# Conditional residual stack on eight cores: another order for the first hidden layer, the modulations and the context's low halves

## The chip, the cores and the metric

The kernel runs on all 8 NeuronCores of one Trainium2 chip. Every core computes half of the tokens of one batch row; no core talks to another. The metric is the device time in microseconds (us) of the slowest core, so whatever the slowest core does sets the number. The engines are named as the profile names them: PE (TensorE, matmuls), DVE (VectorE), ACT (ScalarE), POOL (GpSimd) and SP (SyncE, which issues DMAs).

## The reference, cut to what matters

Four layers with residuals follow each other on `x` (4 rows, 1024 tokens, 512 features). The change touches only the front of the first one:

```python
ctx = causal_ema(x, tau_ctx)                      # a scan over tokens
gate_in = jnp.concatenate([x, ctx], axis=-1)
wg = jax.nn.sigmoid(jnp.einsum('btc,ec->bte', gate_in, Wg) + bg)
gated = x * wg
h1 = jax.nn.gelu(jnp.einsum('btc,hc->bth', x, Wn1) + bn1, approximate=False)
mod = 0.5 + jax.nn.sigmoid(jnp.einsum('bth,dh->btd', h1, Wn2) + bn2)
traces = jax.vmap(lambda tau, m: causal_ema(gated * m[..., None], tau))(tau_raws, jnp.moveaxis(mod, -1, 0))
blend_w = jax.nn.softmax(blend, axis=0)
temporal = jnp.einsum('dbtc,dc->btc', traces, blend_w)
gate = jax.nn.sigmoid(jnp.einsum('btc,ec->bte', temporal, Wtemp) + btemp)
soma = jax.nn.gelu(jnp.einsum('btc,ec->bte', x, Wsoma) + bsoma, approximate=False)
out = jnp.einsum('btc,ec->bte', soma * gate, Wout)
# layer norm, then: a 512x512 product by subject, a Laplacian, and three MLPs of 2048 hidden
```

## The kernel before, in words

**Number format.** Every fp32 operand of a product is split in two fp32r tiles, a high half (`..._hi`, written by an ACT copy) and a low half (`..._lo`, the difference, written by a subtraction on DVE or POOL). A product is three matmuls into one PSUM bank: `three_passes`, lines 167 to 169.

**Tiling.** The 512 features are `K` = 4 chunks of 128 partitions; a core owns 512 tokens. It also reads the 512 tokens before its own (the prefix, `x_prefix`) because the scans carry state from it. `xo` are its own tokens, `xp` the prefix.

**The opening stage, in each engine's own order.** The order is written out by hand, one program per engine, and engines meet only at semaphores.

- PE: 48 matmuls of the gate's `x` part (lines 1601 to 1607) into banks 0 to 3; `h1_product(0)` (own tokens, bank 4) and `h1_product(1)` (prefix, bank 6), 12 matmuls each; four modulations `MODS` = 0, 1, 3, 2 (three matmuls each, banks 4, 5, 7, 6); then `own_context(j)`, the gate's context part of the own tokens, 12 matmuls for each of the four output columns j; then twelve small matmuls (lines 1643 to 1645), whose first one this text uses as the mark for the end of the stage on PE. After it come the gates of the prefix (lines 1653 to 1663), the soma product, with sums over the prefix in it (`carry_sums`, line 1679), and the row product (lines 1738 and 1739).
- ACT: high halves of the prefix, a load of the Gelu table, high halves of the context weights (`context_weights_hi`, line 526), high halves of the own context (`own_context_hi`, line 522), two Gelus for each `h1_part` (517 and 518), a load of the Sigmoid table, four sigmoids of the modulations (575), `sigmoid_wg(0)` (541), and then four additions of one half (580) that hand the modulations to DVE. After those: high halves of the prefix context (530).
- DVE: four scans over the prefix (`prefix_context`), four over the own tokens (`context`, both line 1024), with the low half of `h1` (line 1076) ahead of the last; `ctx_edge` (1089 to 1094); four low halves of the own context (`context_lo`, 1086); the low half of the other `h1`. Then the main loop over k: four multiplications (1211) and four scans (1228) for each chunk; at its end the sums over the prefix are turned into start states, and line 1154 releases PE's row product (`sums_done`).
- POOL: low halves of the own tokens and of the prefix (825, 828), of the context weights (831), a chain of tiny powers (838 to 852), low halves of the prefix context (835), and then one summation after another of the scans' results (`blend`, 816), with weights' low halves (777) between them.

**What sets the end of the stage.** `blend(k)` on POOL and the four scans of DVE feed each other. DVE's last of these steps, the start states, waits for POOL's `blend(3)`; PE's row product waits for those states.

Of the kernel before, what the change touches and what calls it, by code (L numbers as in the profile page):

```python
# [34 lines left out]
D = 4  # L35
# [118 lines left out]
def f(ap):  # L154
    return ap.bitcast(F32)
# [21 lines left out]
def program(nc, ctx, d, out):  # L177
# [9 lines left out]
    def col(name, n=0):  # L187
        at = COLS[name][0] + n
        return small[:, at:at + 1]
# [303 lines left out]
    def _(act):  # L493
        steps = [0]

        def act_chain(ins):
            steps[0] += 1
            ins.then_inc(act_step, 1)

        def act_settled():  # L500
            act.wait_ge(act_step, steps[0])

        def load_table(function, n):
            act.activation(unread[:, n:n + 1], half[:, :], function)
# [6 lines left out]
        def h1_part(i):  # L511
            act.wait_ge(h1_group, i + 1)
            if i:
                act.wait_ge(h1_lo_done, i)
            else:
                act.wait_ge(wn1_done, 1)
            act.activation(h1, psum[:, H1_BANK[i], :], ACT.Gelu, bias=col("bn1"))
            act.activation(h1_hi[i], psum[:, H1_BANK[i], :], ACT.Gelu, bias=col("bn1")).then_inc(h1_hi_done, 1)

        def own_context_hi(k):  # L520
            act.wait_ge(co_done, k + 1)
            act.activation(co_hi[:, k, 0:NT], ctx_o[:, k, 0:NT], ACT.Copy).then_inc(co_hi_done, 1)
# [14 lines left out]
        def sigmoid_wg(j):  # L537
            act.wait_ge(wg_group, j + 1)
            if j >= 2:
                act.wait_ge(gated_used, j - 1)  # L540
            act.activation(gated[:, j % 2, :], psum[:, j, :], ACT.Sigmoid, bias=col("bg", j))\
               .then_inc(sig_done, 1)
# [18 lines left out]
        for k in range(K):  # L561
            act.activation(xp_hi[:, k, 0:NT], x_prefix[:, k, 0:NT], ACT.Copy).then_inc(xp_hi_done, 1)
        load_table(ACT.Gelu, 0)
        for k in range(K):
            context_weights_hi(k)
        for k in range(K - 1):
            own_context_hi(k)
        h1_part(0)
        own_context_hi(K - 1)
        h1_part(1)  # L570
        load_table(ACT.Sigmoid, 1)

        for i, n in enumerate(MODS):
            act.wait_ge(mod_group, i + 1)
            act_chain(act.activation(psum[:, MOD_BANK[n], :], psum[:, MOD_BANK[n], :], ACT.Sigmoid, bias=col("bn2", n)))
        sigmoid_wg(0)
        act_settled()
        act.wait_ge(bg_split, 1)
        for n in (D - 1,) + tuple(range(D - 1)):
# [388 lines left out]
    def _(dve):  # L968
# [105 lines left out]
        def h1_part(i):  # L1074
            dve.wait_ge(h1_hi_done, i + 1)
            dve.tensor_tensor(h1_lo[i], h1, f(h1_hi[i]), ALU.subtract).then_inc(h1_lo_done, 1)

        for k in range(K):
            dve.wait_ge(xo_loaded[k], 16)
            if k == K - 1:  # L1080
                h1_part(0)
            context(ctx_o[:, k, 0:NT], x[:, k, OWN], k, ctx_start[:, k:k + 1]).then_inc(co_done, 1)

        def context_lo(k):
            dve.wait_ge(co_hi_done, k + 1)
            dve.tensor_tensor(co_lo[:, k, 0:NT], ctx_o[:, k, 0:NT], f(co_hi[:, k, 0:NT]), ALU.subtract).then_inc(co_lo_done, 1)

        dve.wait_ge(co_done, K)
        chain(dve.scalar_tensor_tensor(out=ctx_edge[:, :], in0=ctx_o[:, :, LAST], scalar=alpha[:, 0:1],
# [2 lines left out]
        chain(dve.tensor_scalar(ctx_edge[:, :], ctx_edge[:, :], is_first, None, ALU.mult))  # L1092
        settled()
        dve.tensor_tensor(ctx_p[:, :, LAST], ctx_start[:, :], ctx_edge[:, :], ALU.add).then_inc(edge_context, 1)
        for k in range(K):
            context_lo(k)
        extra_tokens()
        h1_part(1)
# [468 lines left out]
    def _(pe):  # L1567
# [16 lines left out]
        def h1_product(i):  # L1584
            hi, lo, c = ((xo_hi, xo_lo, OWN), (xp_hi, xp_lo, PRE))[i]
            for k in range(K):
                last = three_passes(pe, psum[:, H1_BANK[i], :], wn1_hi[:, cols_of(k)], wn1_lo[:, cols_of(k)], hi[:, k, c], lo[:, k, c],
                                    k == 0, k == K - 1)
            last.then_inc(h1_group, 1)
# [18 lines left out]

        pe.wait_ge(wn1_done, 1)
        h1_product(0)  # L1610
        pe.wait_ge(xp_lo_done, K)
        h1_product(1)

        pe.wait_ge(wn2_done, 1)
        pe.wait_ge(h1_lo_done, 1)
        for n in MODS:
            if MOD_BANK[n] == H1_BANK[1]:
                pe.wait_ge(h1_hi_done, 2)
            if MOD_BANK[n] == STATE_BANK:
                pe.wait_ge(edge_context, 1)  # L1620
            three_passes(pe, psum[:, MOD_BANK[n], :], wn2_hi[:, cols_of(n)], wn2_lo[:, cols_of(n)], h1_hi[0], h1_lo[0],
                         True, True).then_inc(mod_group, 1)

        w_c, w_c_lo = w(WGC)

        def own_context(j):
            for k in range(K):
                if j == 0:
                    pe.wait_ge(wgc_lo_done, k + 1)
                    pe.wait_ge(co_lo_done, k + 1)  # L1630
                last = three_passes(pe, psum[:, j, :], w_c[:, k, cols_of(j)], w_c_lo[:, k, cols_of(j)], co_hi[:, k, PRE], co_lo[:, k, PRE],
                                    False, k == K - 1)
            last.then_inc(wg_group, 1)

        for j in range(K):
            own_context(j)

        pe.wait_ge(h1_lo_done, 2)
        pe.wait_ge(sig_done, 1 + MOD_PRE_BANK)
# [379 lines left out]
```

## Time and profile before

| | us |
|---|---|
| three timed runs | 416.05, 416.16, 417.79; median 416.16 |
| the profiled execution | 418.13 |
| its span on the slowest core (core 7) | 416.1 |
| spans of the eight cores | 409.2 to 416.1 |
| PE busy on core 7 | 403.2 (97%) |
| DVE / ACT / POOL busy on core 7 | 304.2 / 155.2 / 112.5 |

The profiled execution was 2.0 us longer than its span, and 2.0 us above the median of the timed runs. "Busy" counts time in which an instruction of the engine ran. The granted clock is given as a share of 2.4 GHz: 1.00 is full, 0.50 is 1.2 GHz. Times in the rows count from the span's start of the core they belong to.

### The profile page before, as it was taken

What the parts mean: (1) busy time and instruction counts of PE and PEld (TensorE: products, weight loads), DVE (VectorE), ACT (ScalarE), POOL (GpSimd) and SP (SyncE); (2) the same over time, 40 slices, a digit from 0 to 9 for tenths busy, and PEclk for the clock granted to TensorE, in tenths of its full rate; (3) what the DMA queues carried; (4) which work ended last, traced back from release to release, by engine and by line L of the source; (5) the groups of instructions that cost most, each with busy time, mean ns of one, the idle gap of its engine ahead of it and who ended that gap; (6) DMA issues with size and microseconds to landing.
All of it is one profiled execution on the core that took longest, in us unless ns stands there. A gap on an engine that the chain in (4) does not pass through costs nothing.

```text
span 416.1 us, 5158 instructions; the slowest of 8 cores (409.2 to 416.1 us)
## 1 busy us (share of the span) xinstructions
PE 403.2 (97%) x2012; PEld 338.5 (81%) x2012; DVE 304.2 (73%) x474; ACT 155.2 (37%) x230; POOL 112.5 (27%) x122
## 2 busy tenths in 40 slices
PE   6979999999999899999999999999999999999997
PEld 6857877999989788888888888888888888888886
DVE  6289998872698989667484836884775746988965
ACT  3278563449775135050412424050505242230400
POOL 1395999978286900000000000000000000100000
PEclk9899999979999989999999999999999999999999
DMA  6943102212100025231322322351213122342002
GB/s 160 299 184 138 66 2 101 102 37 91 78 0 2 0 102 191 76 96 52 106 89 101 102 101 101 106 198 69 103 43 136 56 101 102 116 187 102 0 2 101
DMA packets 7947, 39.51 MB, mean 95 GB/s; under 512 B 1138, under 2 KB 1522, under 8 KB 3828
## 3 DMA queue, kind: packets, MB, share of 16 engines
q1 hardware_dynamic: 6532, 29.74, 21.1%
q0 software_dynamic: 1392, 9.44, 6.3%
q8 instruction: 16, 0.26, 0.2%
q14 instruction: 7, 0.06, 0.0%
HBM read 38.14 MB, written 1.05 MB: 94 GB/s over the span
## 4 chain that ended last, share of the span: by engine, by line
PE 85%; DVE 7%; DMA 3%; ACT 1%; SPq 1%; POOL 1%; issue 1%; DVEq 0%
PE psum L167 26%; PE psum L168 25%; PE psum L169 25%; DMA x_prefix<-in_xp 3%; DVE a_lo L1364 2%; DVE soma L1024 1%; DVE temporal L1024 1%; PE psum L1655 1%; PE psum L1656 1%; PE psum L1663 1%; PE psum L1662 1%; PE psum L1661 1%; PE psum L1657 1%; PE psum L1679 1%; POOL w_lo L777 1%
## 5 line engine op out<-in xcount | busy, mean ns | idle before, releaser
L167 PE MATMUL psum<-a_hi,w_hi 128*128 128x512 f32 (+4 forms) x556 | 204.1, 367 | 3.0 <-DVE a_lo L1364 2.1
L168 PE MATMUL psum<-a_lo,w_hi 128*128 128x512 f32 (+4 forms) x556 | 202.6, 364 | 0.0
L169 PE MATMUL psum<-a_hi,w_lo 128*128 128x512 f32 (+4 forms) x556 | 202.0, 363 | 0.0
L167 PEld LDWEIGHTS psum<-a_hi,w_hi 128*128 128x128 f32 x556 | 106.6, 192 | 21.3 <-DVE a_lo L1364 2.6
L169 PEld LDWEIGHTS psum<-a_hi,w_lo 128*128 128x128 f32 x556 | 106.6, 192 | 16.8
L168 PEld LDWEIGHTS psum<-a_lo,w_hi 128*128 128x128 f32 x556 | 106.6, 192 | 16.5
L747 ACT ACTIVATE a_hi<-psum 128x512 fp32r<-128x512 f32 x48 | 28.4, 599 | 139.5 <-PE psum L169 139.4
L1391 DVE SCALAR_TENSOR_TENSOR a_lo<-psum,a_hi 128x512 fp32r<-128x512 f32 x48 | 32.7, 689 | 59.1 <-ACT a_hi L747 59.0
L509 ACT ACTIVATE w_hi<-raw 128x2048 fp32r<-128x2048 f32 x27 | 51.6, 1910 | 14.2 <-DMA raw<-in_wi,row_at 7.7
L798 POOL DMA_INDIRECT raw<-in_wi,row_at x4 | 3.9, 973 | 166.2 <-DVE x_prefix L1405 166.2
L1396 DVE TENSOR_TENSOR w_lo<-raw,w_hi 128x2048 fp32r<-128x2048 f32 x21 | 47.9, 2281 | 0.0
L1405 DVE SCALAR_TENSOR_TENSOR x_prefix<-raw,hid_h,x_prefix 128x512 f32<-128x512 f32 x45 | 33.8, 752 | 2.5
L777 POOL TENSOR_TENSOR w_lo<-raw,w_hi 128x512 fp32r<-128x512 f32 (+2 forms) x19 | 29.7, 1594 | 9.8 <-DVE w_hi L1306 8.1
L1405 DVE SCALAR_TENSOR_TENSOR x_prefix<-raw,trace,x_prefix 128x512 f32<-128x512 f32 x36 | 27.0, 749 | 0.9
L798 POOL DMA_INDIRECT raw<-in_wo,row_at x4 | 3.7, 936 | 47.4 <-DVE x_prefix L1405 47.4
L1414 DVE STREAM_TRANSPOSE x<-x_prefix 128x512 f32<-128x512 f32 x16 | 11.3, 705 | 0.2
L1418 DVE TENSOR_REDUCE folded<-x 128x16 f32<-128x512 f32 x16 | 11.0, 686 | 0.6
L1364 DVE TENSOR_TENSOR a_lo<-trace,a_hi 128x254 fp32r<-128x254 f32 (+1 forms) x8 | 8.8, 1142 | 2.0 <-ACT a_hi L705 2.0
L1228 DVE TENSOR_TENSOR_SCAN trace<-psum,trace 128x512 f32<-128x512 f32 x8 | 9.1, 1197 | 0.0
L1228 DVE TENSOR_TENSOR_SCAN x_prefix<-psum,x_prefix 128x512 f32<-128x512 f32 x8 | 9.1, 1195 | 0.0
L1281 DVE TENSOR_TENSOR psum<-psum,soma 128x260 f32<-128x260 f32 (+1 forms) x8 | 3.3, 432 | 7.7 <-ACT psum L653 7.7
L1405 DVE SCALAR_TENSOR_TENSOR x_prefix<-raw,head_e,x_prefix 128x512 f32<-128x512 f32 x11 | 8.3, 751 | 0.5
(260 smaller groups left out, 438.0 us busy)
## 6 DMA issues: line engine op xcount, KB each, us to landing
raw<-in_swi SPq DMA_DIRECT2D x8, 1024.0 KB, 4.8
raw<-in_swo SPq DMA_DIRECT2D x8, 1024.0 KB, 4.9
raw<-in_g SPq DMA_DIRECT2D x3, 1024.0 KB, 5.0
raw<-in_wg SPq DMA_DIRECT2D x2, 512.0 KB, 7.6
x<-in_xo SPq DMA_DIRECT2D x4, 256.0 KB, 7.8
x_prefix<-in_xp SPq DMA_DIRECT2D x1, 1024.0 KB, 13.4
raw<-in_wg SPq DMA_DIRECT2D x1, 1024.0 KB, 13.9
raw<-in_wsoma SPq DMA_DIRECT2D x1, 1024.0 KB, 14.1
```

The lines of the kernel that those rows point to most:

```text
L167: pe.matmul(out, w_hi, x_hi, start=start, stop=False)
L168: pe.matmul(out, w_hi, x_lo, start=False, stop=False)
L169: return pe.matmul(out, w_lo, x_hi, start=False, stop=stop)
L509: act.activation(w(n)[0][:], raw_of(n)[:], ACT.Copy).then_inc(w_hi_done, 1)
L747: act.activation(h_hi[u % 2][:, c, OWN], psum[:, hidden_bank(u, c), :], ACT.Relu)\
L777: ins = pool.tensor_tensor(w(n)[1][:, chunks], raw_of(n)[:, chunks], f(w(n)[0][:, chunks]), ALU.subtract)
L1228: ins = dve.tensor_tensor_scan(tr[:, n, 0:NT], decay[:, 1 + n:2 + n].to_broadcast([P, NT]), tr[:, n, 0:NT], 0.0, ALU.mult, ALU.add)
L1364: dve.tensor_tensor(x3_lo[:, k, c], x3[:, k, c], f(x3_hi[:, k, c]), ALU.subtract).then_inc(x3_lo_done, 1)
L1391: dve.scalar_tensor_tensor(out=h_lo[u % 2][:, c, OWN], in0=psum[:, hidden_bank(u, c), :], scalar=0.0, in1=f(h_hi[u % 2][:, c, OWN]), op0=A ...
L1396: dve.tensor_tensor(w(n)[1][:], raw_of(n)[:], f(w(n)[0][:]), ALU.subtract).then_inc(mlp_w_lo_done, 1)
L1405: ins = dve.scalar_tensor_tensor(out=dst, in0=rows_of[:, k, :], scalar=scalars(k), in1=dst, op0=ALU.mult, op1=ALU.add)
L1414: chain(dve.transpose(turned, rows))
```

## The change

Nothing is computed differently; instructions change places on four engines.

- ACT takes up `h1_part(0)` in front of the context weights' high halves, `h1_part(1)` behind the first high half of the own context, and two of the four modulation sigmoids behind `sigmoid_wg(0)`.
- DVE makes the low half of the own `h1` ahead of its second own scan (before: ahead of its fourth), and the low halves of context chunks 0 and 1 ahead of the third and the fourth scan (before: behind all of them).
- PE waits for the prefix's low halves chunk by chunk in `h1_product(1)`, runs two modulations in front of the own context part and two behind its columns 0 and 1, and takes these two columns together, chunk by chunk.

```diff
@@ ACT
         load_table(ACT.Gelu, 0)
+        h1_part(0)
         for k in range(K):
             context_weights_hi(k)
-        for k in range(K - 1):
+        own_context_hi(0)
+        h1_part(1)
+        for k in range(1, K):
             own_context_hi(k)
-        h1_part(0)
-        own_context_hi(K - 1)
-        h1_part(1)
         load_table(ACT.Sigmoid, 1)
...
+        modulation(0)
+        modulation(1)
         sigmoid_wg(0)
+        modulation(2)
+        modulation(3)
         act_settled()
@@ DVE
+        for k in range(K):
+            dve.wait_ge(xo_loaded[k], 16)
+            if k == 1:
+                h1_part(0)
+            if k >= 2:
+                context_lo(k - 2)
+            context(ctx_o[:, k, 0:NT], x[:, k, OWN], k, ctx_start[:, k:k + 1]).then_inc(co_done, 1)
...
-        for k in range(K):
+        for k in range(2, K):
             context_lo(k)
@@ PE
             for k in range(K):
+                if i:
+                    pe.wait_ge(xp_lo_done, k + 1)
...
-        pe.wait_ge(xp_lo_done, K)
         h1_product(1)
...
+        modulations(MODS[0:2])
...
-        def own_context(j):
+        def own_context(columns):
             for k in range(K):
-                if j == 0:
+                if columns[0] == 0:
                     pe.wait_ge(wgc_lo_done, k + 1)
                     pe.wait_ge(co_lo_done, k + 1)
...
-        for j in range(K):
-            own_context(j)
+        own_context((0, 1))
+        modulations(MODS[2:D])
+        for j in range(2, K):
+            own_context((j,))
```

Two places show what this does to the engines' order. First ACT, behind its load of the Gelu table, before; `misc` and `w_hi` of lines 517 and 518 are the two Gelus of `h1`, `w_hi<-raw` the context weights, `a_hi<-soma` the own context (which lives in the tile `soma`):

```order
L526 ACTIVATE w_hi<-raw 128x512 x4
L522 ACTIVATE a_hi<-soma 128x512 x3
L517 ACTIVATE misc<-psum,small 128x512
L518 ACTIVATE w_hi<-psum,small 128x512
L522 ACTIVATE a_hi<-soma 128x512
L517 ACTIVATE misc<-psum,small 128x512
L518 ACTIVATE w_hi<-psum,small 128x512
L504 ACT_TABLE_LOAD
```

and now:

```order
L517 ACTIVATE misc<-psum,small 128x512
L518 ACTIVATE w_hi<-psum,small 128x512
L526 ACTIVATE w_hi<-raw 128x512 x4
L522 ACTIVATE a_hi<-soma 128x512
L517 ACTIVATE misc<-psum,small 128x512
L518 ACTIVATE w_hi<-psum,small 128x512
L522 ACTIVATE a_hi<-soma 128x512 x3
L504 ACT_TABLE_LOAD
```

The first pair of Gelus, which waits for PE's `h1_product(0)`, now stands in front of the weights and of every context chunk; three context chunks, which stood ahead of it, now stand behind the second pair.

Second DVE, from the end of its prefix scans on, before; line 1024 on `soma` is an own scan, line 1076 a low half of `h1`, line 1086 a low half of the own context:

```order
L1072 TENSOR_SCALAR psum<-temporal,small 128x4
L1024 SCALAR_TENSOR_TENSOR soma<-psum,x 128x512 x3
L1076 TENSOR_TENSOR w_lo<-misc,w_hi 128x512
L1024 SCALAR_TENSOR_TENSOR soma<-psum,x 128x512
L1089 SCALAR_TENSOR_TENSOR ctx_edge<-soma,alpha,x_prefix 128x4
L1092 TENSOR_SCALAR ctx_edge<-ctx_edge,small 128x4
L1094 TENSOR_TENSOR temporal<-psum,ctx_edge 128x4
L1086 TENSOR_TENSOR a_lo<-soma,a_hi 128x512 x4
```

and now (the lines' numbers have moved on by 6 or 8):

```order
L1078 TENSOR_SCALAR psum<-temporal,small 128x4
L1030 SCALAR_TENSOR_TENSOR soma<-psum,x 128x512
L1082 TENSOR_TENSOR w_lo<-misc,w_hi 128x512
L1030 SCALAR_TENSOR_TENSOR soma<-psum,x 128x512
L1086 TENSOR_TENSOR a_lo<-soma,a_hi 128x512
L1030 SCALAR_TENSOR_TENSOR soma<-psum,x 128x512
L1086 TENSOR_TENSOR a_lo<-soma,a_hi 128x512
L1030 SCALAR_TENSOR_TENSOR soma<-psum,x 128x512
L1097 SCALAR_TENSOR_TENSOR ctx_edge<-soma,alpha,x_prefix 128x4
L1100 TENSOR_SCALAR ctx_edge<-ctx_edge,small 128x4
L1102 TENSOR_TENSOR temporal<-psum,ctx_edge 128x4
L1086 TENSOR_TENSOR a_lo<-soma,a_hi 128x512 x2
```

The low half of `h1` has moved in front of three of the four own scans (before: of one), and the third and the fourth scan each have a context low half, and with it ACT's high half of the same chunk, in front of them.

## Rows read from the trace of the kernel before

**Rows 1.** Spans and granted clock of the cores: us from first to last instruction.

```profile
core 3: 414.9 us, clock 0.987
core 5: 412.3 us, clock 0.992
core 7: 416.1 us, clock 0.983
```

**Rows 2.** Timeline of PE, core 7: start, us, engine line op tiles, idle before and releaser.

```profile
25.05 0.40 PE L169 MATMUL psum<-a_hi,w_lo 128*128 128x512 f32 x1
25.98 0.50 PE L167 MATMUL psum<-a_hi,w_hi 128*128 128x512 f32 x1 [0.54 <-POOL a_lo L828]
31.57 0.47 PE L167 MATMUL psum<-w_hi 128*128 128x512 f32 x1 [2.55 <-DVE w_lo L1076]
33.41 0.50 PE L167 MATMUL psum<-w_hi 128*128 128x512 f32 x1 [0.21 <-DVE temporal L1094]
46.45 0.17 PE L1643 MATMUL psum<-w_hi 128*128 128x4 f32 x1
77.14 0.96 PE L1679 MATMUL psum<-weights,soma 128*128 128x16 f32 x8
90.56 0.39 PE L1738 MATMUL psum<-w_hi,a_hi 128*128 128x512 f32 x1
```

**Rows 3.** Timeline of ACT, core 7.

```profile
23.78 2.18 ACT L526 ACTIVATE w_hi<-raw 128x512 fp32r<-128x512 f32 x4
29.25 0.67 ACT L517 ACTIVATE misc<-psum,small 128x512 f32<-128x512 f32 x1
38.88 0.68 ACT L580 ACTIVATE misc<-psum,half 128x512 f32<-128x512 f32 x1
```

**Rows 4.** Timeline of POOL, core 7, and its busy time in one stretch.

```profile
25.89 4.99 POOL L831 TENSOR_TENSOR w_lo<-raw,w_hi 128x512 fp32r<-128x512 f32 x4
79.02 1.29 POOL L866 TENSOR_TENSOR a_lo<-temporal,a_hi 128x512 fp32r<-128x512 f32 x1 [0.74 <-ACT a_hi L597]
41.90:83.90 42.00, 42.00 (x221) 35.07 (x220) 38.33 (x48) 20.29 (x34) 39.95 (x33) 0.97 0.17 64
```

**Rows 5.** Timeline of DVE, core 7.

```profile
74.20 0.68 DVE L1121 TENSOR_TENSOR soma<-psum,soma 128x512 f32<-128x512 f32 x1
79.59 1.26 DVE L1245 TENSOR_TENSOR x_prefix<-x_prefix 128x512 f32<-128x512 f32 x1
83.95 0.77 DVE L1249 TENSOR_TENSOR temporal<-temporal,x_prefix 128x512 f32<-128x512 f32 x1 [2.50 <-POOL temporal L816]
87.00 0.17 DVE L1154 TENSOR_TENSOR a_hi<-start_state,a_hi 128x16 fp32r<-128x16 f32 x1
```

**Rows 6.** Timelines of PE and ACT, core 5.

```profile
27.91 0.39 PE L169 MATMUL psum<-a_hi,w_lo 128*128 128x512 f32 x1
86.47 0.39 PE L1738 MATMUL psum<-w_hi,a_hi 128*128 128x512 f32 x1
28.34 0.69 ACT L517 ACTIVATE misc<-psum,small 128x512 f32<-128x512 f32 x1 [1.26 <-PE psum L169]
37.86 0.68 ACT L580 ACTIVATE misc<-psum,half 128x512 f32<-128x512 f32 x1
```

**Rows 7.** Timeline of DVE, core 5.

```profile
22.77 3.65 DVE L1024 TENSOR_TENSOR_SCAN soma<-psum,x 128x512 f32<-128x512 f32 x3
31.63 0.23 DVE L1089 SCALAR_TENSOR_TENSOR ctx_edge<-soma,alpha,x_prefix 128x4 f32<-128x4 f32 x1
32.24 2.49 DVE L1086 TENSOR_TENSOR a_lo<-soma,a_hi 128x512 fp32r<-128x512 f32 x4
85.93 0.17 DVE L1154 TENSOR_TENSOR a_hi<-start_state,a_hi 128x16 fp32r<-128x16 f32 x1
```

**Rows 8.** Busy time by stretch, core 7: PE, PEld, DVE, ACT, POOL, PEclk, DMA.

```profile
82.00:84.00 2.00, 2.00 (x11) 2.00 (x11) 0.05 (x1) 0.25 (x2) 1.85 (x4) 0.50 0.00 0
147.00:150.00 3.00, 2.97 (x16) 2.67 (x15) 2.44 (x6) 0.73 (x2) 0.00 (x0) 0.57 0.02 5
```

More of the change, by code:

```diff
@@ L563, in _, with modulation @@
         load_table(ACT.Gelu, 0)
+        h1_part(0)
         for k in range(K):
             context_weights_hi(k)
-        for k in range(K - 1):
+        own_context_hi(0)
+        h1_part(1)
+        for k in range(1, K):
             own_context_hi(k)
-        h1_part(0)
-        own_context_hi(K - 1)
-        h1_part(1)
         load_table(ACT.Sigmoid, 1)
-        for i, n in enumerate(MODS):
+        def modulation(i):
+            n = MODS[i]
             act.wait_ge(mod_group, i + 1)
             act_chain(act.activation(psum[:, MOD_BANK[n], :], psum[:, MOD_BANK[n], :], ACT.Sigmoid, bias=col("bn2", n)))
+        modulation(0)
+        modulation(1)
         sigmoid_wg(0)
+        modulation(2)
+        modulation(3)
         act_settled()
@@ L1076, in h1_part @@
             dve.tensor_tensor(h1_lo[i], h1, f(h1_hi[i]), ALU.subtract).then_inc(h1_lo_done, 1)
-        for k in range(K):
[L1079 to L1082, printed above, removed]
         def context_lo(k):
@@ L1094, in _ @@
         dve.tensor_tensor(ctx_p[:, :, LAST], ctx_start[:, :], ctx_edge[:, :], ALU.add).then_inc(edge_context, 1)
-        for k in range(K):
+        for k in range(2, K):
             context_lo(k)
@@ L1615, in _, with modulations @@
         pe.wait_ge(h1_lo_done, 1)
[L1616 to L1622, printed above, removed]
+        def modulations(order):
+            for n in order:
+                if MOD_BANK[n] == H1_BANK[1]:
+                    pe.wait_ge(h1_hi_done, 2)
+                if MOD_BANK[n] == STATE_BANK:
+                    pe.wait_ge(edge_context, 1)
+                three_passes(pe, psum[:, MOD_BANK[n], :], wn2_hi[:, cols_of(n)], wn2_lo[:, cols_of(n)], h1_hi[0], h1_lo[0],
+                             True, True).then_inc(mod_group, 1)
+        modulations(MODS[0:2])
         w_c, w_c_lo = w(WGC)
-        def own_context(j):
+        def own_context(columns):
             for k in range(K):
-                if j == 0:
+                if columns[0] == 0:
                     pe.wait_ge(wgc_lo_done, k + 1)
                     pe.wait_ge(co_lo_done, k + 1)
-                last = three_passes(pe, psum[:, j, :], w_c[:, k, cols_of(j)], w_c_lo[:, k, cols_of(j)], co_hi[:, k, PRE], co_lo[:, k, PRE],
-                                    False, k == K - 1)
-            last.then_inc(wg_group, 1)
-        for j in range(K):
-            own_context(j)
+                for j in columns:
+                    last = three_passes(pe, psum[:, j, :], w_c[:, k, cols_of(j)], w_c_lo[:, k, cols_of(j)], co_hi[:, k, PRE], co_lo[:, k, PRE],
+                                        False, k == K - 1)
+                    if k == K - 1:
+                        last.then_inc(wg_group, 1)
+        own_context((0, 1))
+        modulations(MODS[2:D])
+        for j in range(2, K):
+            own_context((j,))
         pe.wait_ge(h1_lo_done, 2)
```

## The prediction

> **What bounds the kernel now.** I read the spans of the cores first [rows 1]: they differ by several us, and only the last one counts. The opening stage has PE's only long wait before 140 us: on core 7 PE is idle 2.55 us in front of the modulations, for DVE's low half of `h1` [rows 2]. It is not PE's product that is late. That ends at 25.45 (25.05 + 0.40), but ACT takes the Gelu up only at 29.25 [rows 3]: in ACT's order it stands behind three context chunks, each of which waits for a scan. Two more waits, 0.54 and 0.21 us, stand beside it. This is what the change takes away.
>
> Then I looked for who is late next, up to the row product. From 41.90 to 83.90 POOL is busy 39.95 of 42.00 us [rows 4], a chain that starts when ACT gives it the prefix context. At its end DVE waits 2.50 us for POOL, and its start states are there at 87.17 (87.00 + 0.17) [rows 5]. PE asks for them at 90.56, but only because its clock was at half in between (0.50 at 82 to 84 us, [rows 8]): from its first carry sum to the row product core 7 takes 13.42 us [rows 2]. Core 5 shows the tie: states at 86.10 (85.93 + 0.17) [rows 7], row product at 86.47 [rows 6]. So after the opening, POOL and DVE set PE's pace to within 0.4 us on a core at full clock. What delays ACT's handing over of the modulations (line 580) and of the prefix context right behind it delays the end.
>
> Last, core 5 differs from core 7. Its `h1_product(0)` ends only at 28.30 (27.91 + 0.39) while its own scans run from 22.77 [rows 6, 7]. On core 7 ACT was late for PE, on core 5 it waited 1.26 us for it, with three context chunks already done.
>
> **The change, part by part.**
>
> Removed, on core 7: up to 2.55 + 0.54 + 0.21 = 3.3 us of PE's waits. Moved without cost: two modulations, the pairs of columns, and the order of the sums are the same matmuls. No DMA moves; SP's load of the tokens waits for the last context low half and slips with it, but the tile is first read behind the second chunk's scans of the main loop, which slip as far.
>
> Added: an order in which nothing of the own context is ready ahead of `h1`. From the end of `h1_product(0)` at time 0, all by durations of rows:
> - ACT's two Gelus: 1.26 (28.34 to 29.60 on core 5, the second 0.57 behind the first and as long, [rows 6]). DVE's low half of `h1` follows beside.
> - Four context weights' high halves: 2.18 [rows 3], then the first context high half 0.63: ready at about 3.9. Before, the weights ran ahead of it all, and three chunks too.
> - DVE: low half 0 (0.7), third scan (3.65 / 3 = 1.22, [rows 7]), low half 1 (0.7), fourth scan (1.22): ready at about 7.7 if nothing disturbs it. Before, the fourth scan came straight behind the low half of `h1`, and on core 5 the edge could start at 31.63 [rows 7], at 3.3 of this count.
> - The edge, 0.6 (31.63 to 32.24), and low halves 2 and 3, half of 2.49 [rows 7]: 9.6.
> - PE: 6 matmuls of chunk 2 start with its low half, then 6 of chunk 3 and 6 of the second modulations: 54 matmuls took 13.04 from 33.41 to 46.45 [rows 2], 0.24 each with their hand-overs, so 18 x 0.24 = 4.3 from 0.6 before that: 13.3. The last one's result is there 0.4 later (its length in [rows 2]), ACT's last sigmoid takes 0.68 as line 580 does, and line 580 can start at about 14.4. The first two sigmoids and the table load lie beside this.
>
> POOL now stands in DVE's way too. Its four low halves of the context weights take 1.25 us each (4.99 / 4, [rows 4]) and used to run beside scans, which read one SBUF tensor; now they wait for the weights' high halves and run beside the context low halves, which read two. What such a meeting costs is in two rows: DVE's sum of two SBUF tensors takes 1.26 us beside POOL's line 866 and ends 0.54 us behind POOL's end, and 0.77 without such a neighbour [rows 4, 5]. I take it that DVE gets in only between two of POOL's instructions. Low half 0 then waits some 0.5 us. Low half 1 comes just as POOL changes from one instruction to the next, since a scan and a POOL step are 1.22 and 1.25 long: it costs nothing or a whole 1.25. So line 580 starts 14.9 to 16.1 us behind the end of `h1_product(0)`.
>
> The Trainium skill says the same of the cause (GPSIMD Engine Reference, Specifications): GpSimd shares its SBUF interfaces with VectorE, and contends with instructions with two SBUF inputs. By that rule the upper end would hold, without it the lower end less 0.3; the rows above agree with it.
>
> On core 5 that is 28.30 + 14.9 to 16.1 = 43.2 to 44.4, where before it was 37.86: 5.3 to 6.5 us later. POOL's chain has no slack, so the start states come at 86.10 + 5.3 to 6.5 = 91.4 to 92.6; PE, which has two waits of a scan's length more than before and no more, has to wait for them: row product 4.9 to 6.1 later (against 86.47, [rows 6]). Behind it every PE wait is on work that PE's own products release, so core 5 ends at 412.3 + 4.9 to 6.1 = 417.2 to 418.4.
>
> On core 7: 25.45 + 14.9 to 16.1 = 40.4 to 41.6 against 38.88 [rows 3], 1.5 to 2.7 later. PE's mark (line 1643) comes 24 matmuls, 5.8 us, behind the second modulations: 25.45 + 13.8 to 15.0 + 5.8 = 45.0 to 46.2 against 46.45, 0.2 to 1.4 earlier. But the first carry sum needs the last gated prefix, which was there at 74.88 (74.20 + 0.68, [rows 5]) and is now at 76.4 to 77.6: PE comes 0.8 us early to 0.5 late against 77.14. With the same half clock behind it core 7 ends at 415.3 to 416.6.
>
> So the last core is no longer one whose prefix landed late, but one whose own tokens did: 417.2 to 418.4, middle 417.8. I add 0.9 for the clock: each core now waits some 1.9 us for the start states, straight behind the sums that half of the cores already left at half clock; behind the 2.1 us wait at 145 us on core 7 it fell too (0.57, [rows 8]). A fall costs up to 1.7, and I take half. Span 418.7 against 416.1: +2.6. The profiled execution would be 420.7 instead of 418.13. It was 2.0 above the median of the timed runs, 416.16; I take the difference over: 418.8.
>
> **The rivals.**
>
> *Nothing in sum.* The runs that are timed may have all cores like core 7, the prefix late and the own product early. Then PE's gain is eaten in the carry sums, and the end moves by -0.8 to +0.5: 415.4 to 416.7. For it: core 7, and core 3 at 414.9, end last now [rows 1]. Against it: core 5 is only 3.8 us behind core 7, and gains nothing.
>
> *Faster.* If POOL and DVE's chain is not bound as I read it, because the low halves slip in beside POOL and the modulations' hand-over comes no later, PE's mark moves by 1.4 us (the better end above) to 3.3 (all waits gone and none new), and the end with it: 2.4 in the middle, 413.7 as a span, 413.8 on the median. For it: PE is the engine with 97% busy. Against it: the tie of 0.37 us on core 5; it is void once the hand-over slips by more than that.
>
> *Slower still, through the clock.* This is a mechanism of its own: PE now has waits of 0.7 to 1.5 us before three context chunks, then about 1.9 us before the row product. If the clock falls in both places on the last core, two falls of 1.7 us stand on top of the middle: 417.8 + 3.4 = 421.2 span, less 416.1, on the median: 421.3. Against it: core 7's wait of 2.55 us left its clock untouched.
>
> **How the numbers follow.** A measurement of this kernel can tell about 0.5%, 2.1 us, from no change: below 414.1 is faster, above 418.2 slower. My forecast (own-token core last, middle near 418.8, its own range 417.3 to 420.2) has 0.55; nothing in sum 0.22; faster 0.10; the clock twice 0.13. Slower by over 0.5%: 0.42 of the forecast's 0.55 and all 0.13, 0.55. Same: 0.13 + 0.22 + 0.03 of the faster case, whose poorer end lies inside the bound, 0.38. Faster: 0.07. The range 415.0 to 421.6 leaves out most of the faster case and the far ends.
>
> **What would show it.** Right: line 580's successor (586) 15 to 16 us behind the end of `h1_product(0)` on every core; on a core like 5, POOL's first prefix low half 5 to 6 us later; PE idle some 2 us before the row product, for DVE's start states; DVE's context low halves at 1.0 to 1.9 us instead of 0.65 beside POOL's weights. Wrong: PE reaching the row product with the states long there, POOL's chain starting no later, or the slowest core again one with an early own product and a shorter span.

## The result: 0.9% slower, and the trace of the changed kernel

| | before | changed |
|---|---|---|
| median, 12 executions each, us | 416.38 | 419.94 |
| lowest | 414.96 | 419.13 |
| ratio, 95% interval | | 1.0088 (1.0067 to 1.011) |
| profiled execution: span of the slowest core | 416.1 | 419.2 |
| PE busy on it | 403.2 | 405.3 |

In most comparisons some executions had one or more pairs of cores at a lower clock; ratios, and all medians from the experiments on, leave them out. Line numbers of ACT, DVE and PE are here those of the changed kernel: 586 is the former 580, 1082 and 1086 the low halves of `h1` and of the own context, 1102 the edge, 1162 the start states, 1658 PE's mark, 1694 the sums over the prefix, 1753 the row product.

The cores of the changed kernel, answering to [rows 1]:

```profile
core 3: 416.6 us, clock 0.984
core 4: 413.3 us, clock 0.992
core 5: 412.2 us, clock 0.996
core 7: 419.2 us, clock 0.975
```

ACT on core 7, answering to [rows 3]:

```profile
27.87 0.69 ACT L517 ACTIVATE misc<-psum,small 128x512 f32<-128x512 f32 x1 [6.08 <-PE psum L169]
29.03 2.19 ACT L526 ACTIVATE w_hi<-raw 128x512 fp32r<-128x512 f32 x4
42.48 0.69 ACT L586 ACTIVATE misc<-psum,half 128x512 f32<-128x512 f32 x1
```

The Gelu now waits 6.08 us for PE: ACT is there long before the product. All that follows it is what the change put there, and the hand-over (line 586) starts 14.61 us behind it. On the eight cores this distance is 14.57 to 14.63: it no longer depends on when the prefix lands. Before, the hand-over stood 18.6 to 18.8 us behind the start of the prefix scans on six cores, and 9.52 behind line 517 on core 5, whose own product was late [rows 6]. Core 3 of the kernel before is the exception, at 19.4: there the same wait as on core 7 was followed by half clock (PE's first matmul behind the wait, and the busy time by stretch right behind it: PE, PEld, DVE, ACT, POOL, PEclk, DMA):

```profile
31.66 0.47 PE L167 MATMUL psum<-w_hi 128*128 128x512 f32 x1 [2.55 <-DVE w_lo L1076]
32.00:34.00 2.00, 2.00 (x7) 1.55 (x6) 1.90 (x6) 1.25 (x3) 1.53 (x7) 0.54 0.00 0
```

So the wait that the change takes away cost one core of eight some 0.6 us more than its length.

DVE on core 7, answering to [rows 5]:

```profile
31.84 1.04 DVE L1086 TENSOR_TENSOR a_lo<-soma,a_hi 128x512 fp32r<-128x512 f32 x1 [0.71 <-ACT a_hi L522]
34.01 0.66 DVE L1086 TENSOR_TENSOR a_lo<-soma,a_hi 128x512 fp32r<-128x512 f32 x1
36.42 0.17 DVE L1102 TENSOR_TENSOR temporal<-psum,ctx_edge 128x4 f32<-128x4 f32 x1
36.50 1.28 DVE L1086 TENSOR_TENSOR a_lo<-soma,a_hi 128x512 fp32r<-128x512 f32 x2
87.51 0.77 DVE L1257 TENSOR_TENSOR temporal<-temporal,x_prefix 128x512 f32<-128x512 f32 x1 [2.50 <-POOL temporal L822]
90.54 0.18 DVE L1162 TENSOR_TENSOR a_hi<-start_state,a_hi 128x16 fp32r<-128x16 f32 x1
```

Low half 0 takes 1.04 us beside POOL, low half 1 only 0.66. The second one did meet POOL as well, but there POOL paid, with 1.81 us for a step that took 1.28 two steps earlier:

```profile
33.99 1.81 POOL L837 TENSOR_TENSOR w_lo<-raw,w_hi 128x512 fp32r<-128x512 f32 x1
```

At the far end nothing has changed: DVE waits 2.50 us for POOL as before, and the start states begin 48.06 us behind the hand-over (90.54 - 42.48), where the kernel before had 48.12 (87.00 - 38.88, [rows 5, 3]).

PE on core 7, answering to [rows 2]:

```profile
33.03 0.47 PE L167 MATMUL psum<-a_hi,w_hi 128*128 128x512 f32 x1 [1.04 <-DVE a_lo L1086]
37.33 0.47 PE L167 MATMUL psum<-a_hi,w_hi 128*128 128x512 f32 x1 [0.89 <-DVE a_lo L1086]
47.17 0.17 PE L1658 MATMUL psum<-w_hi 128*128 128x4 f32 x1
77.94 0.39 PE L167 MATMUL psum<-a_hi,w_hi 128*128 128x260 f32 x1 [0.28 <-DVE x_prefix L1219]
78.63 1.04 PE L1694 MATMUL psum<-weights,soma 128*128 128x16 f32 x8
81.43 1.72 PE L1694 MATMUL psum<-weights,soma 128*128 128x16 f32 x8
93.72 0.39 PE L1753 MATMUL psum<-w_hi,a_hi 128*128 128x512 f32 x1
```

and the busy time by stretch, answering to [rows 8] (PE, PEld, DVE, ACT, POOL, PEclk, DMA):

```profile
76.00:80.00 4.00, 3.65 (x30) 3.26 (x29) 4.00 (x5) 0.00 (x0) 3.86 (x4) 1.00 0.28 96
84.00:88.00 4.00, 4.00 (x20) 4.00 (x20) 1.50 (x3) 1.81 (x3) 3.85 (x6) 0.50 0.00 0
88.00:92.00 4.00, 4.00 (x24) 4.00 (x23) 3.69 (x22) 2.18 (x6) 2.49 (x3) 0.60 0.03 1
```

The opening waits are down from 3.30 to 1.93 us, and PE still reaches its mark later. That is not the new order: up to the own product nothing changes on PE, and that product ends at 27.83 here and at 25.45 before. From its end to the mark PE takes 19.3 us instead of 21.0. There is a new short wait, 0.28 us at 77.94, for DVE's reading of the modulations; behind it the second half of the sums takes 1.72 us a group instead of 0.96, at half clock. From the first sum to the row product core 7 takes 15.09 us (93.72 - 78.63), before 13.42. Behind the row product both kernels take the same 325.5 us. So all of the 3.1 us of the two profiled executions lies ahead of it: mark +0.7, mark to first sum +0.8, first sum to row product +1.7.

### The profile page after: what moved, and what is told of

It is laid out like the page before. It is cut to its first block, busy times and chain, and to the rows that moved or that the text cites. A ratio compares the mean times of both kernels' runs of the same rounds, so it can differ in the third digit from the quotient of the medians.

```text
span 419.2 us, 5160 instructions; the slowest of 8 cores (411.4 to 419.2 us)
## 1 busy us (share of the span) xinstructions
PE 405.3 (97%) x2012; PEld 340.5 (81%) x2012; DVE 305.6 (73%) x474; ACT 154.9 (37%) x230; POOL 114.7 (27%) x122
## 3 DMA queue, kind: packets, MB, share of 16 engines
HBM read 38.14 MB, written 1.05 MB: 93 GB/s over the span
## 4 chain that ended last, share of the span: by engine, by line
PE 80%; DVE 8%; POOL 5%; ACT 3%; DMA 2%; issue 1%; SPq 0%; POOLq 0%; DVEq 0%; ACTq 0%
PE psum L167 25%; PE psum L168 25%; PE psum L169 24%; POOL w_lo L783 2%; DMA x<-in_xo 2%; POOL temporal L822 2%; DVE a_lo L1372 2%; PE psum L1694 1%; PE psum L1611 1%; PE psum L1614 1%; PE psum L1617 1%; DVE x_prefix L1219 1%; DVE trace L1236 1%; DVE trace L1219 1%; DVE a_lo L1399 1%
## 5 line engine op out<-in xcount | busy, mean ns | idle before, releaser
L168 PEld LDWEIGHTS psum<-a_lo,w_hi 128*128 128x128 f32 x556 | 106.8, 192 | 16.4
L1404 DVE TENSOR_TENSOR w_lo<-raw,w_hi 128x2048 fp32r<-128x2048 f32 x21 | 47.9, 2282 | 0.0
L1611 PE MATMUL psum<-a_hi,w_hi 128*128 128x512 f32 x16 | 5.3, 462 | 4.4 <-ACT a_hi L558 4.4
L603 ACT ACTIVATE a_hi<-temporal 128x512 fp32r<-128x512 f32 x4 | 2.5, 633 | 17.6 <-POOL temporal L822 15.1
```

What stands on the lines that cost most here:

```text
L168: pe.matmul(out, w_hi, x_lo, start=False, stop=False)
L1404: dve.tensor_tensor(w(n)[1][:], raw_of(n)[:], f(w(n)[0][:]), ALU.subtract).then_inc(mlp_w_lo_done, 1)
```

## The law of the stage, read over all cores

With S for the start of line 586 (580), the hand-over, eight cores of each kernel give:

- the start states come at S + 48.05 (47.9 to 48.2), in both kernels;
- the first sum over the prefix comes at the mark + 30.7 if nothing stops PE (all cores of before), else at S + 36.15 (all cores of the changed kernel, each with a wait of 0.2 to 0.3 us ahead of it);
- the row product comes 10.35 us behind the first sum at full clock, or 0.32 behind the start of the states, whichever is later. Where the clock falls it is more. In the kernel before it is 10.35 on four cores, 11.9 on two and 13.4 on two; in the changed kernel 12.15, 13.55 and 15.1, and no core is spared. On cores 4 to 6 the fall only fills the time until the states are there:

```profile
82.00:84.00 2.00, 2.00 (x11) 2.00 (x11) 0.33 (x1) 1.14 (x2) 2.00 (x5) 0.50 0.00 0
```

That row is core 4, on which the start states begin at 87.77 and the row product at 88.09.

The mean of S over the cores is 37.12 before and 39.88 in the changed kernel. The landings differ between the two executions. By the rule of before (the later of 18.7 behind the start of the prefix scans and 9.6 behind the end of the own product) the changed kernel's landings would give 36.4, an estimate from its eight cores; so the new order itself costs some 3.4 us of S. Two things are then to be tested: whether S alone carries the loss, and what the clock has to do with it.

## Experiments on what makes the hand-over late

**Two halves of the change.** PE's part alone, on the kernel before, with the order of ACT's four sigmoids that goes with it (cut to the order of PE's products):

```diff
-        for n in MODS: ... four modulations
+        modulations(MODS[0:2]); own_context((0, 1)); modulations(MODS[2:D])
```

> The kernel before with the change on PE alone (waits by chunk, two modulations behind columns 0 and 1, pairs of columns) and the order of ACT's four sigmoids that goes with it; ACT's Gelus and DVE stand as before. Rival (C), the second modulations behind 24 context matmuls are most of the loss: line 580 comes 3.3 us later against the start of the prefix scans (22.1 us behind it instead of 18.8), PE's mark within 0.5 us of before, time 418.5 to 420. Rival (E), the loss is ACT's and DVE's new order (h1 taken up ahead of the context): the time is that of before, 416.0 to 416.8.

Measured: 418.86 (9 executions), ratio 1.0073 (1.0044 to 1.0103). S came 21.8 to 22.6 us behind the start of the prefix scans, or 12.7 behind line 517 where that was late. On core 1:

```profile
28.30 0.69 ACT L517 ACTIVATE misc<-psum,small 128x512 f32<-128x512 f32 x1 [0.47 <-PE psum L169]
38.25 0.69 ACT L541 ACTIVATE gated<-psum,small 128x512 f32<-128x512 f32 x1 [2.21 <-PE psum L169]
41.01 0.69 ACT L586 ACTIVATE misc<-psum,half 128x512 f32<-128x512 f32 x1
```

ACT now waits 2.21 us for column 0 and then for the modulations behind 24 context matmuls. S is 3.0 to 3.8 later than by the rule of before. The ratio is near the 1.0088 of the whole change: here rival C held, and E, by which ACT's and DVE's new order is the whole loss, fell.

The other half, ACT's and DVE's new order with all modulations in front, on PE and on ACT (cut to PE's calls):

```diff
-        modulations(MODS[0:2]) ... modulations(MODS[2:D])
+        modulations(MODS)
```

> The changed kernel with all four modulations in front of the own context, on PE and on ACT. Rival (C): the two modulations behind columns 0 and 1 are what makes the hand-over late, so the changed kernel without them is faster, by up to 3 us (417 to 418). Theory (A): the third modulation waits for the context edge, 8.7 us behind the product's end, PE stands idle for it, column 0 ends only some 15.3 us behind the product's end; line 586 at 16.4 instead of 14.6, PE's mark 2.5 us later, time 421.7 to 422.4.

Measured: 423.77 (3 executions), ratio 1.0166 (1.0132 to 1.0199), against 1.0088 for the changed kernel. Rival C fell here: without the late modulations the kernel is slower. The direction of A held, the size did not: S came 18.4 to 19.8 behind line 517 instead of 16.4. PE stood 5.8 us idle for the edge, and then ran at half clock (core 0: 0.50 from 38 to 42 us), which I had not counted:

```profile
37.81 0.80 PE L167 MATMUL psum<-w_hi 128*128 128x512 f32 x1 [5.79 <-DVE temporal L1102]
```

So neither half is good alone. In DVE's new order the second modulations are well placed behind the context; in the old order they cost 3.0 to 3.8 us of S. The two halves do not add: by the ratios they cost some 3.0 and 6.9 us apart, and 3.7 together.

**The low halves between the scans.**

```diff
-            if k >= 2:
-                context_lo(k - 2)
...
-        for k in range(2, K):
+        for k in range(K):
             context_lo(k)
```

> The changed kernel with the context low halves 0 and 1 behind the scans again (the low half of h1 stays ahead of the second scan). Theory (A): scans end 1.9 us sooner, the edge is there at 6.3 us behind the product's end, low half 0 at 7.0, and PE's 24 matmuls of columns 0 and 1 then run through without a wait; line 586 at 15.0 to 15.5 instead of 14.6, so the time is 420.3 to 420.8. Rival (D): the low halves between the scans and their meeting with POOL are the cost; without them line 586 comes at 13.5 and the time is 418.5 to 419.

Measured: 423.9 and 424.5 (2 executions), against 416.8 for before; S at 17.5 to 18.6 behind line 517. Both expectations missed. PE on core 4:

```profile
37.40 0.77 PE L167 MATMUL psum<-a_hi,w_hi 128*128 128x512 f32 x1 [4.04 <-DVE a_lo L1086]
37.97 0.63 PE L168 MATMUL psum<-a_lo,w_hi 128*128 128x512 f32 x1
38.40 0.63 PE L169 MATMUL psum<-a_hi,w_lo 128*128 128x512 f32 x1
42.45 0.40 PE L167 MATMUL psum<-a_hi,w_hi 128*128 128x512 f32 x1
```

The matmuls stand 0.43 apart instead of 0.23 until 42.2. One wait of 4.04 us was followed by 4.8 us at half clock, eleven matmuls at 0.2 extra each. All eight cores have this wait and a fall behind it; on four (2, 3, 6 and 7) the fall is shorter, and S is 17.5 to 17.7 instead of 18.3 to 18.6. The changed kernel's waits of 1.04 and 0.89 were followed by no fall on any core. That is what the low halves between the scans are worth: 2.9 to 4.0 us of S.

**The weights' high halves.**

```diff
-        h1_part(0)
         for k in range(K):
             context_weights_hi(k)
+        h1_part(0)
```

> The changed kernel with the context weights' four high halves ahead of the first Gelu pair again. My theory (A): the time is set by ACT's hand-over of the modulations (line 586), which hangs on the end of h1_product(0) through ACT and DVE. Without the 2.2 us of weights in that chain the first context low half comes 2 us sooner, but DVE still has three scans, three low halves and the edge in its order, so low half 2 comes 1.2 us sooner: line 586 at 13.4 us behind the start of line 517 instead of 14.6, POOL's low halves of the weights beside DVE's idle time, time 418.3 to 419.0 against 419.9. Rival (B), the hand-over does not matter and the loss is PE's own order or the clock: line 586 moves as said, the time stays within 0.4 of 419.9.

Measured: 420.02 (4 executions), ratio 1.008 (1.0054 to 1.0107). S at 13.45 to 14.45 behind line 517, not 13.4 throughout, and the time did not move beyond the interval of the changed kernel. Five cores have S at 22.65 to 22.71 behind the start of the prefix scans: with the 2.2 us gone, POOL's low halves of the weights, which follow those of the prefix, run until 29.58 on core 1, and DVE's low half of `h1` beside them takes 1.73 us instead of 0.69. On core 3, which ends last in this profile (419.6), one more instruction of DVE (line 1219 at 75.47) takes 2.82 us beside POOL where the other seven cores show 1.6, and PE waits 1.49 instead of 0.28 us ahead of the sums. So taking the 2.2 us out of the chain did not bring the loss back; S moved by 0.2 to 1.2 us only, and the interval still reaches down to what theory A had for the time (418.3 to 419.0), so this run alone decides nothing between A and B.

**One column instead of two.**

```diff
-        own_context((0, 1))
+        own_context((0,))
```

> The changed kernel with only column 0 of the own context in front of the second two modulations, instead of columns 0 and 1. 12 matmuls less stand in front of them, but PE then waits longer for low halves 1 and 2. Theory (A): the last low half comes 9.9 us behind the product's end as before, three matmuls and six of the modulations follow, so line 586 starts at 13.0 instead of 14.6 and the start states 1.6 us sooner; PE's mark is 1.4 us later and PE becomes the bound, time 418.4 to 419.2 against 419.9. Theory (F), from the kernel with the low halves behind the scans, where one PE wait of 4.0 us was followed by matmuls at half clock: if the waits here, 1.0, 1.0 and 1.9 us, bring the clock down too, the gain is lost, 419.9 to 421.

Measured: 420.81 (6 executions, 417.7 to 422.3), ratio 1.0102 (1.0055 to 1.0149). In S both theories hold, on different cores; the time is that of F. Four cores have S at 13.19 to 13.21 behind line 517, as A said (13.0), and the other four at 15.2 to 15.7. The first two waits do not differ, 1.05 and 0.84 us. The third is 1.58 on a core of the first kind, and 1.59 on core 2, one of the second:

```profile
30.64 0.47 PE L167 MATMUL psum<-a_hi,w_hi 128*128 128x512 f32 x1 [1.04 <-DVE a_lo L1086]
32.42 0.47 PE L167 MATMUL psum<-a_hi,w_hi 128*128 128x512 f32 x1 [0.84 <-DVE a_lo L1086]
34.95 0.76 PE L167 MATMUL psum<-a_hi,w_hi 128*128 128x512 f32 x1 [1.59 <-DVE a_lo L1086]
```

Its first matmul behind the third wait takes 0.76 and the next twelve 0.63 each. On core 4, of the first kind, it took 0.47. On the other three cores of the second kind (1, 3 and 6) the half clock sets in already ahead of the third wait, which is then 1.00 to 1.37 us. In the profiled execution the two cores that end last (415.5) are of the second kind.

## Experiments on whether the hand-over carries the loss

**A later hand-over, nothing else.** On the kernel before, ahead of line 580:

```diff
+        for _ in range(3):      # 6 in the second run
+            act_chain(act.activation(last_mod[:, :], psum[:, MOD_BANK[D - 1], :], ACT.Identity, bias=half[:, 0:1]))
+            act_settled()
```

> The kernel before with three more additions of one half on ACT in front of line 580, each waited for, which write what line 580 then writes again: only the hand-over and what stands behind it on ACT comes later, by 3 times 0.7 = 2.1 us; PE's opening is untouched. The traces so far give the start states 48.0 us behind the hand-over in all kernels, and in the kernel before PE asks for them 0.4 us behind that, so theory (A) has 0.4 us of slack: start states 2.1 later, row product 1.7 later, time 418.1 to 419.5, the upper part if the clock falls on more cores. Rival (B), the hand-over is not on the path: 416.3 to 417.2.

> The same with six such additions: the hand-over 4.3 us later. Theory (A): undamped, so 2.1 to 2.2 us more than with three, 420.3 to 422.0. Rival (B): under 418. If a part of it is damped, the step from three to six is under 1.5 us.

Measured: with three, 416.97 (6 executions), ratio 0.9996 (0.9958 to 1.0033); with six, 423.14 (3 executions), ratio 1.0133 (1.0057 to 1.0209). Neither is what A said: 2.16 us cost nothing that can be told (-1.8 to +1.4 us), 4.3 us cost some 5.5, with an interval of 2.4 to 8.7. With three, the profile has four cores (2 to 5) without the lower clock, and they did lose 1.9 (row product 0.32 behind the start of the states, 1.9 to 2.0 later than their mark would have it). But the core that ends last in the kernel before has a fallen clock, and on it 3.56 us lie between the start of the states and PE's asking for them (90.56 - 87.00, [rows 2, 5]). There a delay of 2.16 can hide; that it did so in the timed executions is an argument so far, and the last two runs test it. With six, the first sum has to wait 1.6 to 1.7 us as well, and all eight cores fell to half clock inside the sums.

**The clock taken out.** The 32 matmuls of the sums over the prefix move only 16 columns each. Four times the columns, the same sums in more places (cut; DVE's reading of the sums is set to the wider spacing):

```diff
-                last = pe.matmul(psum[:, CARRY_BANK, j * WEIGHTS:(j + 1) * WEIGHTS], gated_prefix[...], weights[:, i, :],
+                last = pe.matmul(psum[:, CARRY_BANK, j * 4 * WEIGHTS:(j + 1) * 4 * WEIGHTS]..., gated_prefix[...],
+                                 weights[:, i, :].unsqueeze(1).to_broadcast([P, 4, WEIGHTS]),
```

> The changed kernel with wider carry sums: each of the 32 matmuls of the sums over the prefix takes its 16 columns four times over (64 columns, the same sums in more places), nothing else. In the profiles so far the granted clock of a core falls right behind these sums or inside them, and on every core of the changed kernel, where PE stood 0.3 us idle ahead of them; that made 12.2 to 15.1 us from the first sum to the row product against 10.35 on an unbroken core of before. Theory (H): the fall is brought on by the short wait and by how little these thin matmuls do together; with more columns in them the clock stays up, the row product comes 0.3 us behind the start states on all cores and the slowest core gains up to 2.9: 417.0 to 418.5. Rival (I): the wait alone brings it on, or the width does not matter: 419.5 to 420.3, or up to 0.8 more if a wide matmul takes longer than its 0.10 us. In both cases the hand-over stays 14.6 us behind line 517.

Measured: 418.41 (7 executions), ratio 1.006 (1.002 to 1.0099). By its interval this is not clear of the changed kernel's 1.0088; the trace tells more. S held (14.57 to 14.63). PE on core 7:

```profile
77.10 0.39 PE L167 MATMUL psum<-a_hi,w_hi 128*128 128x260 f32 x1 [0.29 <-DVE x_prefix L1219]
77.79 1.08 PE L1694 MATMUL psum<-weights,soma 128*128 128x64 f32 x8
80.37 1.00 PE L1694 MATMUL psum<-weights,soma 128*128 128x64 f32 x8
89.96 0.47 PE L1754 MATMUL psum<-w_hi,a_hi 128*128 128x512 f32 x1 [1.59 <-DVE a_hi L1162]
```

and the stretch behind the sums on the same core (PE, PEld, DVE, ACT, POOL, PEclk, DMA):

```profile
84.00:88.00 4.00, 4.00 (x36) 4.00 (x36) 1.45 (x3) 1.56 (x4) 3.85 (x5) 1.00 0.00 0
```

The same 0.29 us wait stands ahead of the sums, a group takes 1.00 instead of 0.96, and the clock stays at 1.00. The other seven cores read alike. What the half clock had covered is now seen: PE stands 1.58 to 1.66 us idle for the start states on every core. Theory H held: the wait alone does not bring the fall on.

**The same two with the clock out of the way.**

> The kernel before with the wider carry sums alone. Theory (H), from the two runs with them: the clock stays up between the carry sums and the row product on every core, so all cores take 10.35 to 10.7 us there; half of the cores of before took 1.5 to 3.1 more, its slowest core 3.1. The slowest core of a run gains 1 to 2: 414.3 to 415.3 where before has 415.9 to 416.8, ratio 0.996 to 0.998. Rival (J): the cores with the fall are by chance not those that end last, or the clock then falls elsewhere: ratio 0.999 to 1.001.

> The same with three more additions of one half ahead of line 580, so the hand-over is 2.16 us later. In late_handover the full-clock cores ended 1.9 us later and yet the time of the slowest core did not move. Theory (A with H): there the slowest cores had a fallen clock, and with it 3.2 to 3.7 us between the start states and PE's asking for them, which hid the delay. With no such falls the delay is paid by every core: 1.8 to 2.0 more than before_wide, ratio 1.001 to 1.003 to before. Rival (K): the delay of the hand-over is not paid, as late_handover's median says: within 0.5 of before_wide.

Measured, 12 executions each: before_wide 415.88, ratio 0.9975 (0.9957 to 0.9993); late_wide 417.60, ratio 1.0011 (0.9997 to 1.0025). The step between them is 1.7 us for 2.16 of delay; rival K, within 0.5, fell. late_wide's hand-over on core 2, its start states, and PE:

```profile
41.38 0.69 ACT L583 ACTIVATE misc<-psum,half 128x512 f32<-128x512 f32 x1
```

```profile
89.43 0.18 DVE L1157 TENSOR_TENSOR a_hi<-start_state,a_hi 128x16 fp32r<-128x16 f32 x1
```

```profile
89.75 0.47 PE L1742 MATMUL psum<-w_hi,a_hi 128*128 128x512 f32 x1 [1.66 <-DVE a_hi L1157]
```

48.05 again from the hand-over to the states, and 0.32 to the row product. On all eight cores the wait at the row product is 1.57 to 1.68. From the first sum to the row product they take 12.08 to 12.26 us, where all eight cores of before_wide take 10.35: of the 2.16 us, 1.7 to 1.9 are paid, and the rest is the slack. So the chain from the hand-over to the row product passes a delay on. Where it seemed to cost nothing, in late_handover, the clock is what differs: with the fall out of the way the same delay is paid.

With the wide sums on both sides, the change costs about what it cost without (1.006 against 0.9975; 1.0088 against 1), though these two ratios are from different comparisons and their intervals leave 0.3 to 1.4%. The wide sums gave the kernel before 1.0 us (0.25%) and the changed one some 1.2 (not clear of noise). As far as these intervals go, the clock behind the sums costs both kernels a like amount, and the difference between them is the hand-over.

**A better order.** The kernel before, ACT's order alone changed (and the prefix's low halves waited for by chunk):

```diff
-        for k in range(K - 1):
-            own_context_hi(k)
         h1_part(0)
-        own_context_hi(K - 1)
+        for k in range(K - 1):
+            own_context_hi(k)
         h1_part(1)
         load_table(ACT.Sigmoid, 1)
+        own_context_hi(K - 1)
```

> The kernel before with ACT's order alone changed in another way (and the prefix's low halves waited for by chunk): the weights' high halves stay first, the first Gelu pair comes ahead of the context chunks, the second pair and the Sigmoid table load ahead of the last chunk; DVE and PE stay as before. Theory (A): on a core whose prefix lands late the low half of h1 is there 1.9 to 2.2 us sooner, so the hand-over comes about 16.3 us behind the start of the prefix scans instead of 18.8 and PE's mark moves with it; on a core whose own product ends late nothing is lost (hand-over 9.2 to 9.5 behind it). The slowest core gains 1.5 to 2, time 414.5 to 415.8 against 416.4 to 416.9. Rival (G): the slowest core is as often one whose own tokens land late, and the time stays within 0.5 of before.

> The kernel before with ACT's Gelu pairs early (as in the run gelu_early) and the wider carry sums. There PE does not wait ahead of the sums, yet four of eight cores took 11.9 to 13.4 us from the first sum to the row product instead of 10.4. Theory (H): all cores take 10.4 to 10.6; the slowest core of a run gains about 1 to 1.5 us over gelu_early, time 413.3 to 414.6 against 415.3 there. Rival (I): 414.8 to 415.8.

Measured: gelu_early 415.27 (6 executions), ratio 0.9954 (0.992 to 0.9989); with the wide sums 414.49 (10 executions), ratio 0.9947 (0.9923 to 0.9971). Both are faster than both kernels of this document. Over both runs S came 9.15 to 9.2 behind line 517 on cores with a late own product, where before had 9.5, and 17.1 to 18.5 behind the prefix scans elsewhere, where before had 18.7. I had said 16.3: DVE's low half of `h1` meets POOL and takes 1.59 us on core 5, where 0.69 is its length alone. In gelu_wide the row product starts 0.32 behind the states on all cores, so POOL and DVE now bound the stage. The states come 48.4 to 48.6 behind S in these two runs (on one core at 48.05), not 48.05 as in the others; what takes the 0.4 us was not looked into. Whether the wide sums add to the early Gelus can't be told: the two intervals overlap.

## Why the prediction was right, and where its steps missed

- **Sign and range.** Slower by over 0.5% was the likeliest case at 0.55; the time, 419.94, lies inside 415.0 to 421.6 and 1.1 above the forecast of 418.8.
- **Count from the product to the hand-over.** 14.9 to 16.1 was predicted; 14.6 was measured on all cores, just below the range. The clean count of 14.4 was nearly all of it. Low half 0 paid 0.4 for POOL instead of 0.5; low half 1 paid nothing (0.66 on all cores), so the branch with 1.25 us did not occur. The Trainium skill (GPSIMD Engine Reference, Specifications) tells of contention of GpSimd with VectorE instructions of two SBUF inputs. The low half 0 beside POOL, 1.04 us instead of 0.66, agrees with it in kind.
- **The chain without slack.** Right: 48.1 before, 48.06 after, and late_wide shows the delay paid. The slack was taken as 0.4 us on core 5; PE's row product starts 0.32 behind the start of the states wherever it waits for them, and 0.54 on core 5, so it was some 0.2 there. Right too that the second modulations behind 24 context matmuls and the waits for low halves set S.
- **The slowest core.** Right: core 7 was last, with a Gelu that waits 6.08 us for its own product.
- **The step that failed: what PE does in the meantime.** I let PE come at full clock and wait 1.9 us for the states, with 0.9 for a possible fall. In the trace PE waits only on cores 4 to 6, for 0.04 to 0.14 us, behind a fall of their own; on the other five the states start 1.6 to 3.2 us before PE asks, which I had named as a sign against me. The sums' first wait, at the gated prefix, I had worked out for core 7 alone (36.0 behind the hand-over; 36.15 measured) and taken for harmless. It stands on all cores, and the clock falls behind it. On core 7 the term is 2.9 us (row product 3.18 behind the start of the states instead of 0.32), not 0.9. The price of a fall, up to 1.7, stood on no row and was too small as well: core 7 of the kernel before had already lost 3.1 (13.42 against core 5's 10.35). The 1.6 us wait that I had drawn is what after_wide shows.
- **Why the forecast was near all the same.** The hand-over term was too large (15.5 in the middle against 14.6, from a product that ended at 28.3 where the last one now ended at 27.8), the clock term too small by 2.0. Their sum came out within 0.5 us of the span. That the two misses cancelled is luck. The other half of the 1.1 us is the step from a profiled execution to the median: 2.0 was taken over from the kernel before, and 1.5 measured (421.42 - 419.94). Also I set a clean core of after against before's core 7, whose own fall (13.42 instead of 10.35) is as large. In the difference of the two kernels the clock is small, as far as the runs with wide sums can tell.
- **PE's order.** "Moved without cost" held for the opening (mark 19.3 us behind the product's end, 19.6 to 20.8 predicted), but pe_alone shows that the same move costs 3.0 to 3.8 us at the hand-over in the old order of ACT and DVE.
- **A reading.** The wait of 2.55 us is not PE's only long one before 140 us: on core 7 PE also waits 2.36 us ahead of the gate's first matmul (9.74). The change does not touch it, and nothing in the sum rests on it.

## What to carry to other kernels

Ask first which late event the next engines count from: here everything up to the row product stands at a fixed distance behind one ACT instruction, so an order that spares PE 1.4 us of waits and delays that instruction by 2.8 or more loses. Judge such a move with the order of the other engines in place: the two halves of this change cost 3.0 and 6.9 us apart and 3.7 together. And when a probe delay costs nothing, look whether the core that sets the time was slowed by something else at the same place before calling the path free.

## What the runs showed of the hardware that I had not expected

- The granted clock fell behind thin matmuls even without a wait. With 16 columns in each of the 32 sums, four of eight cores of before and all eight of the changed kernel went to half clock there; with 64 columns none of 32 cores in four kernels did, at 0.04 us more for eight matmuls. In before_wide that alone gave 0.25% (0.07 to 0.43).
- Idle time cost more than its length. In front of the own context a wait of 4.04 us was followed by 4.8 us at half clock, a loss of 2.2 more. In one_column two waits of 1.05 and 0.84 us, 0.9 us of matmuls apart, were followed by it on three cores of eight, and with a third of 1.59 on a fourth; the other four had the same three waits and no fall. In the changed kernel 1.04, 0.14 and 0.89 were followed by it on none of eight. The wait of 2.55 us in the kernel before was followed by it on core 3 and not on core 7. Where the border lies, these runs don't tell.
- Meeting POOL cost DVE up to a whole POOL step: the edge's first instruction, 0.23 us by itself, took 1.29 in lows_behind (core 4) and ended at 36.19, where POOL's last low half ended at 36.18; the low half of `h1` took 1.73 instead of 0.69 in weights_first.
